# Starting the first attention units after half of the query and key projections

### What does this kernel compute?

```python
h = jnp.maximum(_layernorm(x, axis=-1), 0.0)
q = heads(h @ Wq + bq)
k = heads(h @ Wk + bk)
v = heads(h @ Wv + bv)
scores = jnp.einsum('bhnd,bhmd->bhnm', q, k) / np.sqrt(HD)
scores = jnp.where((adj == 0)[:, None, :, :], -jnp.inf, scores)
attn = jax.nn.softmax(scores, axis=-1)
ctx = jnp.einsum('bhnm,bhmd->bhnd', attn, v)
x = x + ctx.transpose(0, 2, 1, 3).reshape(BT, N, D) @ Wo + bo
```

### What does the change do?

Only chunks 2 and 3 and three value pairs stand before the first scores. Chunks 4 to 7 are put into the unit loop, after the scores of units 2, 4, 6 and 8. ScalarE writes the float16 high part straight from PSUM, VectorE the low part from PSUM, bias and high part in one instruction; the wide buffer is gone, and the query scale is multiplied into the weights once at the start. The key parts of head 0 are stacked by DMAs that ScalarE issues; SyncE issues the query parts of head 0 first, then the heads in order. Waits follow.

```diff
--- before.py
+++ after.py
@@ -57,6 +57,7 @@
     UNITS = NT * H
     GROUPS = UNITS // HG
     CHUNKS_BEFORE = 2
+    LATE_CHUNKS = {1: 4, 3: 5, 5: 6, 7: 7}
     AHEAD = 4
 
     ctx = ExitStack()
@@ -96,7 +97,6 @@
                     for k in range(2))
         x_next = qkparts[:, NT * D:2 * NT * D].rearrange("p (t d) -> p t d", t=NT)
         vm_wide = pbuf[:, 0:2, :].rearrange("p a (t d) -> p (a t) d", d=D)
-        whole = pbuf[:, 0:2, :].rearrange("p a (t d) -> p (a t) d", d=512)
         adj_int = headpairs[:, :].bitcast(i32).rearrange("p (t n) -> p t n", t=NT)
         PT = wide[:, :].rearrange("p (b r t n) -> p b r t n", b=2, r=HG, t=NT)
         R = wide[:, :].rearrange("p (b r n) -> p b r n", b=2, r=HG)
@@ -197,6 +197,8 @@
                 dve.wait_ge(w_small, 11 * 16)
 
                 nc.vector.tensor_scalar(bq_c[:, :], bq_c[:, :], QSCALE, None, ALU.mult)
+                nc.vector.tensor_scalar(wq[:, :, :].rearrange("p t d -> p (t d)"),
+                                        wq[:, :, :].rearrange("p t d -> p (t d)"), QSCALE, None, ALU.mult)
                 dve.wait_ge(ident_set, 4)
                 nc.vector.tensor_tensor(both[:, :], identF[:, 0:H], identF[:, H:2 * H], ALU.add)
 
@@ -220,7 +222,7 @@
                 steps.after(n)
 
 
-        names = ["x_in", "x_taken", "q_parts", "k_parts", "v_ready", "qk_psum", "v_psum", "qk_wide",
+        names = ["x_in", "x_taken", "q_parts", "k_parts", "v_ready", "qk_psum", "v_psum", "qk_high",
                  "scores", "z_ready", "p_ready", "turned", "pt_even", "pt_odd", "pv_done", "rden_ready",
                  "sums_spread", "sums_copied", "ctx_ready", "projected",
                  "adj_cast", "adjT_psum", "adjT_ready",
@@ -331,11 +333,15 @@
             nc.scalar.activation(hT[:, :, 2 * k * P:(2 * k + 2) * P], bank[b].rearrange("p (c n) -> p c n", c=DT),
                                  ACT.Relu).then_inc(S[f"hT_ready{L}"], 1)
 
+        def chunk_bank(p):
+
+            return bank[4 + p] if p < 4 else bank[6 + p % 2]
+
         def query_key_chunk(p):
 
             c, isk, nh = p // 4, (p // 2) % 2, p % 2
             for k in range(DT):
-                last = nc.tensor.matmul(bank[4 + p % 4], (wk if isk else wq)[:, k, c * P:(c + 1) * P],
+                last = nc.tensor.matmul(chunk_bank(p), (wk if isk else wq)[:, k, c * P:(c + 1) * P],
                                         hT[:, k, nh * 512:(nh + 1) * 512], start=(k == 0), stop=(k == DT - 1))
             return last
 
@@ -386,17 +392,14 @@
                 @block.sync
                 def _(sp):
 
-                    sp.wait_ge(S["q_parts"], 2 * NH)
-                    for h in range(2):
-                        stack(sp, QP, (QH, QH, QL, QL), h, S[f"query_pairs{h}"])
-                    sp.wait_ge(S["k_parts"], 2 * NH)
-                    for h in range(2):
-                        stack(sp, KP, (KH, KL, KH, KL), h, S[f"key_pairs{h}"])
-                    for h in range(2, HG):
+                    sp.wait_ge(S["q_parts"], NH)
+                    stack(sp, QP, (QH, QH, QL, QL), 0, S["query_pairs0"])
+                    sp.wait_ge(S["k_parts"], NH)
+                    for h in range(1, HG):
                         stack(sp, QP, (QH, QH, QL, QL), h, S[f"query_pairs{h}"])
                         stack(sp, KP, (KH, KL, KH, KL), h, S[f"key_pairs{h}"])
-                    sp.wait_ge(S["q_parts"], 2 * DT * NH)
-                    sp.wait_ge(S["k_parts"], 2 * DT * NH)
+                    sp.wait_ge(S["q_parts"], DT * NH)
+                    sp.wait_ge(S["k_parts"], DT * NH)
                     for h in range(HG, H):
                         stack(sp, QP, (QH, QH, QL, QL), h, S[f"query_pairs{h}"])
                         stack(sp, KP, (KH, KL, KH, KL), h, S[f"key_pairs{h}"])
@@ -479,25 +482,26 @@
                 @block.scalar
                 def _(act):
 
-                    for p in range(2 * DT * NH):
-
-                        c, isk = p // 4, (p // 2) % 2
+                    def high_part(p):
+
+                        c, isk, nh = p // 4, (p // 2) % 2, p % 2
                         if p >= CHUNKS_BEFORE:
                             act.wait_ge(S["qk_psum"], p + 1 - CHUNKS_BEFORE)
-                        if p >= 4:
-                            act.wait_ge(S["k_parts" if isk else "q_parts"], 2 * (p % 2 + 1))
-                        nc.scalar.activation(whole[:, p % 4, :], bank[4 + p % 4], ACT.Identity,
-                                             bias=(bk_c if isk else bq_c)[:, c:c + 1],
-                                             scale=1.0 if isk else QSCALE).then_inc(S["qk_wide"], 1)
+                        if p == 2:
+                            act.wait_ge(S["x_taken"], 1)
+                        nc.scalar.activation((KH if isk else QH)[:, c, nh * 512:(nh + 1) * 512], chunk_bank(p), ACT.Identity,
+                                             bias=(bk_c if isk else bq_c)[:, c:c + 1]).then_inc(S["qk_high"], 1)
+
+                    for p in range(4):
+                        high_part(p)
+                    act.wait_ge(S["k_parts"], NH)
+                    stack(act, KP, (KH, KL, KH, KL), 0, S["key_pairs0"])
 
                     def exp_unit(u):
                         g, r = unit(u)
                         act.wait_ge(S["z_ready"], u + 1)
                         if u >= 3:
                             act.wait_ge(S["turned"], 2 * (u - 3) + 2)
-                        if u == 0:
-                            act.wait_ge(S["q_parts"], 2 * DT * NH)
-                            act.wait_ge(S["k_parts"], 2 * DT * NH)
                         nc.scalar.activation(pbuf[:, u % 3, :], zbuf[:, u % 3, :], ACT.Exp, bias=nmax[:, u:u + 1],
                                              scale=-1.0, accum_out=den[:, HG * g + r:HG * g + r + 1])\
                             .then_inc(S["p_ready"], 1)
@@ -522,6 +526,8 @@
                             turned_odd(u - 2)
                         if u < UNITS:
                             exp_unit(u)
+                        if u in LATE_CHUNKS:
+                            high_part(LATE_CHUNKS[u])
                         if u >= 10 and (u - 10) % HG == 0 and (u - 10) // HG < GROUPS:
                             spread_copy((u - 10) // HG)
 
@@ -643,10 +649,21 @@
                         last.then_inc(done, 1)
 
 
-                    for p in range(CHUNKS_BEFORE, 2 * DT * NH):
-                        if p >= 4:
-                            pe.wait_ge(S["qk_wide"], p - 3)
+                    for p in range(CHUNKS_BEFORE, 4):
                         query_key_chunk(p).then_inc(S["qk_psum"], 1)
+
+                    def late_chunk(p):
+
+                        if p < 6:
+                            pe.wait_ge(S["v_ready"], p - 1)
+                        else:
+                            pe.wait_ge(S["q_parts"], NH + p - 5)
+                        query_key_chunk(p).then_inc(S["qk_psum"], 1)
+
+                    def values(k):
+
+                        pe.wait_ge(S["q_parts" if k < 2 else "k_parts"], k % 2 + 1)
+                        project_pair(0, k, wv, S["v_psum"])
 
                     def scores(u):
                         g, r = unit(u)
@@ -678,7 +695,9 @@
                         if quarter == 0:
                             pe.wait_ge(S["pt_even"], units_until(g))
                             pe.wait_ge(S["pt_odd"], units_until(g))
-                            if g >= 2:
+                            if g < 2:
+                                pe.wait_ge(S["k_parts"], NH + g + 1)
+                            else:
                                 pe.wait_ge(S["ctx_ready"], g - 1)
                             if g >= NT + 2:
                                 pe.wait_ge(S["x_done0"], g - NT - 1)
@@ -707,11 +726,9 @@
                                                     wo[:, c, :], start=(c == 0), stop=(c == NG - 1))
                         last.then_inc(S["projected"], 1)
 
-                    for k in range(NT // 2):
-                        pe.wait_ge(S["qk_wide"], 2 * DT * NH - 3 + k)
-                        project_pair(0, k, wv, S["v_psum"])
-                        if k == 1:
-                            scores(0)
+                    for k in range(3):
+                        values(k)
+                    scores(0)
                     for u in range(UNITS + 13):
                         if u == 2:
                             pe.wait_ge(S["v_ready"], NT // 2)
@@ -719,6 +736,10 @@
                             turn(u - 2)
                         if u + 1 < UNITS:
                             scores(u + 1)
+                        if u == 0:
+                            values(3)
+                        if u in LATE_CHUNKS:
+                            late_chunk(LATE_CHUNKS[u])
                         if u >= 12 and (u - 12) % HG == 0 and NT <= (u - 12) // HG < GROUPS:
                             project_out((u - 12) // HG)
                         if u == 9:
@@ -911,17 +932,17 @@
```

(27 more changed lines are left out.)

### Where does the old version spend its time?

The page is one execution under the profiler, slowest core; times in us unless marked ns, Lnnn a source line. Parts: engine busy times, 40 slices in busy tenths (PEclk is TensorE's granted clock), DMA queues, the critical chain, the costliest instruction groups (busy, mean ns, idle before and its releaser), DMA issues. The chain is left out here.

```text
span 6457.5 us, 127132 instructions
## 1 busy us (share of the span) xinstructions
PE 5585.2 (86%) x50520; PEld 3528.6 (55%) x50520; DVE 5237.1 (81%) x9638; ACT 3952.9 (61%) x5869; POOL 1063.3 (16%) x703
## 2 busy tenths in 40 slices
PE   7979799797997979979799797997979979798797
PEld 4547365473654736547365573645636456364563
DVE  7878888788887788877888778877788777887778
ACT  5646666466664666646666466765567655676556
POOL 0120201202012030120301212012120121201212
PEclk9999899898998989989899898999989989899999
DMA  2010110201102011020110200102001010011101
GB/s 79 28 61 7 60 34 28 66 2 59 34 28 66 4 58 34 27 66 6 55 34 27 66 27 34 34 27 66 28 33 34 34 60 28 35 33 47 46 28 40
DMA packets 127181, 252.66 MB, mean 39 GB/s; under 512 B 23232, under 2 KB 59712, under 8 KB 126528
## 3 DMA queue, kind: packets, MB, share of 16 engines
q1 hardware_dynamic: 124688, 242.83, 11.6%
q10 hardware_dynamic: 1840, 0.96, 0.1%
HBM read 159.29 MB, written 17.30 MB: 27 GB/s over the span
## 5 line engine op out<-in xcount | busy, mean ns | idle before, releaser
L938 DVE CUSTOM_DVE_ANT_0 zbuf<-pair,maskN 128x1024 f32<-128x1024 f32 x1024 | 1250.3, 1222 | 83.2 <-PE pair L660 64.4
L501 ACT ACTIVATE pbuf<-zbuf,nmax 128x1024 f32<-128x1024 f32 x1024 | 1168.9, 1142 | 127.7 <-DVE nmax L938 127.7
L1112 DVE TENSOR_TENSOR zbuf<-headpairs,adjT 128x1024 f32<-128x1024 f32 x1024 | 1229.3, 1280 | 0.0
L575 ACT ACTIVATE wide<-zbuf,kexp,b 128x1024 f32<-128x1024 f32 x1024 | 1174.8, 1230 | 82.7 <-DVE zbuf L1112 64.5
L671 PE MATMUL pair<-identF,pbuf 128*128 128x128 f32 x8192 | 1114.4, 279 | 65.6 <-DVE wide L947 65.6
L313 POOL TENSOR_TENSOR rstd<-vareps,nhalf 128x2 f32<-128x2 f32 x324 | 276.5, 853 | 4947.7 <-DVE vareps L289 4946.0
L671 PEld LDWEIGHTS pair<-identF,pbuf 128*128 128x128 f32 x8192 | 878.4, 141 | 303.0 <-issue 185.5
L510 ACT ACTIVATE wide<-pair 128x512 f32<-128x512 f32 x1024 | 611.1, 597 | 408.9 <-PE pair L671 377.8
L947 DVE COPY wide<-pair 128x512 f32<-128x512 f32 x1024 | 706.9, 690 | 126.5 <-PE pair L671 108.0
L837 PE MATMUL pair<-wide,V 128*32 128x512 f32 x4096 | 560.7, 620 | 102.2 <-ACT wide L575 102.2
L688 PE MATMUL pair<-wide,V 128*32 128x128 f32 x16384 | 643.1, 278 | 0.6
(11 more groups left out here) (150 smaller groups left out, 7913.5 us busy)
## 6 DMA issues: line engine op xcount, KB each, us to landing
headpairs<-in_adj SPq DMA_DIRECT2D x136, 512.0 KB, 8.8
headpairs<-qkparts SPq DMA_DIRECT2D x1024, 64.0 KB, 2.0
headpairs<-steep_rows SPq DMA_DIRECT2D x128, 512.0 KB, 7.2
qkparts<-in_x SPq DMA_DIRECT2D x17, 1024.0 KB, 5.7
out<-x SPq DMA_DIRECT2D x64, 256.0 KB, 2.2
w<-in_L_gnn_W SPq DMA_DIRECT2D x2, 256.0 KB, 8.3
steep_rows<-zbuf SPq DMA_DIRECT2D x16, 32.0 KB
wq<-in_L_gnn_Wq SPq DMA_DIRECT2D x1, 256.0 KB, 4.6
```

The lines of the kernel that those rows point to most:

```text
L501: nc.scalar.activation(pbuf[:, u % 3, :], zbuf[:, u % 3, :], ACT.Exp, bias=nmax[:, u:u + 1], scale=-1.0, accum_out=den[:, HG * g + r:HG * ...
L575: nc.scalar.activation(R[:, g % 2, r, :], zbuf[:, u % 3, :], ACT.Relu, bias=kexp[:, 2, h:h + 1], scale=b2[:, jt, h:h + 1]).then_inc(S["r_r ...
L938: nc.vector.tensor_tensor_reduce(out=zbuf[:, u % 3, :], in0=pair[u % 2][:, :], in1=maskN[:, it, :], scale=-1.0, scalar=3e38, op0=ALU.add, ...
L1112: nc.vector.tensor_tensor(zbuf[:, u % 3, :], steepT[:, h, :], adjT[:, jt, :], ALU.mult)\
```

### What were the times without the change?

| what | value |
|---|---|
| time, median of 3 | 6463.7 us (6463.15 to 6475.99) |
| span of the profiled execution | 6457.5 us |
| TensorE busy | 5585.2 us (86%) |
| VectorE busy | 5237.1 us (81%) |
| ScalarE busy | 3952.9 us (61%) |
| GpSimd busy | 1063.3 us (16%) |
| DMA, mean | 39 GB/s |

### What happened to the run time?

Run time stayed within half a per cent, up by 0.34%.

The changed kernel takes 6486.88 us (median of 15 runs) against 6471.08 us of the kernel before on the same occasions. The ratio is 1.0034, with a 95% interval of 1.0024 to 1.0044: slower by a third of a per cent, some 22 us or 1.4 us per batch by the ratio. The two medians lie 15.8 us apart, the two profiled executions 27.5 us: single runs of the kernel before are spread over 32 us, those of the changed kernel over 9. Forecast were 6438 us.

A forecast was written before the change was run, and what follows sets the result against it. TensorE was taken to set the pace where a batch begins. Filling 2.4 us of its idle time, less new gaps, was to net 1.6 us per batch, over 16 batches 25 us, to 6438 us, range 6412 to 6461.

The forecast's parts named there:

- The head of the batch would be shorter by 4.3 us: Start of a batch: with four chunks moved from in front, the first scores could run some 4.3 us earlier.
- The parts from ScalarE's queue: Batch head: four key-part copies issued as quickly as SyncE's, 0.63 us each, landing in 2.0 us, ready at 2057.3 to 2057.9.
- the wait before the first scores: Batch head: a new TensorE gap of 0.4 to 0.8 us before the first scores.
- TensorE's work is unchanged and only its idle time can be filled: Units 0 to 8: moved chunks fill 2.4 us of TensorE's idle time; net gain 1.6 us per batch.
- New gaps in the unit loop: Unit loop: TensorE would wait for VectorE only some tenths of a us.
- The mechanism was named as a way to be slower: Unit loop: late chunks stall the chain TensorE, ScalarE, VectorE, TensorE; with slow copy issues 6496 us; slower overall chance 0.08.
- Four stalls of 0.5 us: Unit loop, slower case: every late chunk stalls the chain through TensorE, ScalarE and VectorE by 0.5 us.
- a start 2.4 us later: Batch head, slower case: copies issued by ScalarE cost twice as much, so the start comes 2.4 us later.
- Copies for the next heads would keep up: Unit loop: eight copies at 0.63 us per two units just keep up with about 4.7 us per two units.
- The saved casts and copies of VectorE and ScalarE lie off the path: Batch start: work saved on VectorE and ScalarE lies off the path that sets the time; no size given.

### Why was the prediction wrong?

The main cause of the measured outcome: four of the eight query and key chunks now run between the attention units, and VectorE's program has the low part of each such late chunk directly ahead of the copy of a transposed tile, at a point where its high part is not yet written. VectorE waits for ScalarE, ScalarE waits for TensorE's chunk, and TensorE then waits for VectorE's copy. In the trace of the changed kernel VectorE idles 1.21 us ahead of the low part and TensorE 0.95 us ahead of the next transposition (0.74 and 1.79 us at the first of the four). The stretch from the mask of unit 0 to that of unit 9 grew from 17.5 to 23.6 us per batch, more than the 3.9 us that the head of the batch gained. With that one low part moved behind the copy, and nothing else changed, the kernel took 6436.7 us in place of 6486.9 us: 0.52% faster than the kernel before in place of 0.34% slower.

- **The head of the batch would be shorter by 4.3 us: about right, 3.9 us on average.** The first mask came 16.8 us after the first key chunk before and 12.9 us after. The forecast was worked out on a batch with a granted clock of 0.90 in the head; the changed kernel had 0.77 to 0.79 there in every batch but the first, and its eight matmuls of the key chunks took 6.54 us in place of 5.29. Against that very batch the first scores came only 3.1 us earlier; against the batches before that had a clock as low (0.82 to 0.83), the first mask came 4.6 us earlier. The parts from ScalarE's queue were right: four issues took 2.71 us, 0.68 each where 0.63 were taken, and landed in 2.2 us where 2.0 were taken. So was the wait before the first scores, 0.65 us where 0.4 to 0.8 were forecast.
- **TensorE's work is unchanged and only its idle time can be filled, so 1.6 us per batch are won: right for the order that the forecast had in mind, not for the one in the program.** With the low part behind the copy, TensorE's idle time between the masks of units 0 and 9 fell from 2.7 to 20.30 - 19.85 = 0.45 us in one batch (0.3 to 1.4 over all). Averaged over 15 batches the head was 4.2 us shorter and the stretch from unit 0 to 63 2.5 us longer than before, so 1.7 us stayed. That this kernel's 6436.7 us lie beside the 6438 forecast is part luck: the forecast is 25 us below 6463.7 us, the measurement 37 us below the 6473.75 us that the kernel before took on that occasion.
- **New gaps in the unit loop would be only "some tenths where TensorE waits for VectorE": this step failed.** The waits behind the four late chunks were 1.79 + 3 x 0.95 = 4.6 us per batch; of the 1.79, 1.23 stood there before the change. TensorE's idle time in the stretch was 4.5 us, where the forecast's terms leave less than 1. The forecast treated TensorE as the only engine of the loop and let the low part run in whatever hole VectorE had. But between units 3 and 8 VectorE had no hole in the kernel before and TensorE already waited 0.25 us at each copy, and the diff puts the low part ahead of that copy. From the end of a late chunk to the second transposition behind it the chain is high part 0.69, low part 0.75, copy 0.68 us and the handovers, 2083.53 - 2081.27 = 2.26 us; TensorE has only one transposition and one pair of scores to put into it.
- **The mechanism was named as a way to be slower, but with too small a stall and too small a chance.** Four stalls of 0.5 us in a chain through the three engines were to cost 2 us per batch, and a start 2.4 us later, from copies issued at twice the cost, another 2.4, for 6496 us. The stalls were about twice as long, and the costly issues did not happen, so the two errors partly cancel against the 6486.9 us measured. A slower result had a chance of 0.08 in all, though the order that causes the stall stands in the diff.
- **Copies for the next heads would keep up: right.** In the batch looked at no scores of units 1 to 8 wait for a DMA; the only such wait is the 0.65 us before unit 0. In the whole execution these waits come to 11.8 us, one per batch.
- **The saved casts and copies of VectorE and ScalarE lie off the path: right for the old order.** With the direct split alone and all chunks in front, the kernel took 6466.2 us, a ratio to the kernel before of 0.9993 (0.9981 to 1.0004).

The Trainium skill, page "Perfetto Trace Analysis", section "Optimization Strategy", says to look for the gaps of the limiting engine and for the semaphore that ends them. The trace agrees: the gap of 0.95 us carries the name of the copy at its end, and one step further back the copy's engine shows the 1.21 us it waited for ScalarE.

What stays open: how much of the 22 us is due to the granted clock, since no run held it fixed. Up to unit 9 the changed kernel loses 2.26 us per batch on average. Some 0.8 us of that go with the clock in the head, which was at its lower level for the longer time in 7 of 15 batches before and in all 15 after; at an equal clock the head gains 4.6 us and the loss is 6.1 - 4.6 = 1.5 us. Behind unit 63 the changed kernel wins 0.47 us, so that the two nearly cancel. Whether the change itself brings the lower clock in the head is not shown.

### What carries over to other kernels?

When work is moved out of a serial head into a running loop, write down for each engine where the new instructions stand in its order and what is not yet ready there. Behind them stand instructions that another engine needs, and an in-order engine passes its wait on to them. Put the consumer of a late result behind the loop's own copy, or an iteration later: either alone turned 0.34% slower into 0.5 to 0.6% faster here. The sum over the limiting engine's work gives the best case only; the forecast needs the chain through the others as well.

### What did the hardware show beyond that?

**The granted clock makes batches of one execution differ.** Another batch of the kernel before, from the first key chunk to the first mask, in busy time by stretch (length, then PE, PEld, DVE, ACT, POOL, granted clock, DMA):

```profile
2849.20:2866.90 17.70, 17.69 (x44) 9.31 (x45) 10.94 (x18) 4.12 (x6) 1.05 (x1) 0.82 0.32 78
```

The batch on which the forecast was worked out has 16.30 us and a granted clock of 0.90 for the same 44 matmuls. TensorE had stood idle for over 5 us ahead of its key chunk there and runs at 1.2 GHz for (1 - 0.90) x 2 x 16.3 = 3.3 us of that stretch; here it is (1 - 0.82) x 2 x 17.7 = 6.4 us, and the stretch is 1.4 us longer. Of the 15 batches behind the first, 7 had the long form before, all 15 in the changed kernel, 12 with the low part behind the copy as well as with it one unit later, 10 with the direct split alone and all chunks in front. With the low part behind the copy, the clock also fell to 0.90 in the layer after attention in 4 of 16 batches, with the low part one unit later in 2. Before and with the split alone it was at least 0.97 there, in the changed kernel always 1.00. A batch without that and one with it, from the mask of unit 63 to layer 2's first masked product:

```profile
1791.40:1857.80 66.40, 63.49 (x608) 51.62 (x608) 39.24 (x121) 21.78 (x36) 11.57 (x12) 1.00 0.10 37
2586.60:2659.30 72.70, 69.89 (x608) 55.74 (x608) 39.37 (x122) 21.78 (x36) 11.60 (x12) 0.90 0.15 56
```

That is 6.3 us more for the same 608 matmuls, with TensorE busy in 69.89 of 72.70 us, and more than the 6.1 us that the change adds between the masks of units 0 and 9. Over the four batches it comes to 25 us in that execution. What brings it on was not tried. Per-batch times are to be compared at an equal clock.

**A VectorE cast took longer while GpSimd ran.** The cast of a wide float32 chunk in SBUF to float16, by line, in the kernel before (duration min/median/max), and the new low part that reads PSUM and SBUF, in the kernel after:

```profile
L922 DVE CAST qkparts<-pbuf x128: 419/427/4165, 46.5 to 6072.2; 128x512 f16<-128x512 f32 x128
```

```profile
L941 DVE SCALAR_TENSOR_TENSOR qkparts<-pair,bq_c,qkparts x64: 741/751/753, 46.8 to 6109.6; 128x512 f16<-128x512 f32 x64
```

In each of the 16 batches one cast began while GpSimd's 4.5 us addition was running. These 16 took 1.0 to 4.17 us against 0.43 for all the others, and each ended 0.3 us behind the addition. The low part, at the same place beside the same addition, never took over 0.753 us. The Trainium skill, page "Perfetto Trace Analysis", section "Optimizing Scalar/DVE Operations", says that GpSimd and VectorE share an SBUF read port, which a VectorE operation using both of its ports holds exclusively. The traces agree in that the two engines got into each other's way at the cast; here it was VectorE that waited, and that this port is the reason no run isolates. Getting rid of the slow casts brought no time here, because TensorE and not the parts set the pace in the head.
